# Graph attention and 30 FFN steps on one core: order of the residual subtraction, the statistics, the power and the products

### Which function is being tuned?

```python
x = x + gnn(layernorm(x), adj, gnn_W, gnn_a)      # graph attention, 4 heads, then ELU
x = x + ffn(layernorm(x), ln_w, ln_b, W, b)

def step(h, _):                                   # 30 times inside ffn
    h = h + 0.01 * jnp.tanh(h)
    h = h * jax.nn.sigmoid(h)
    h = _layernorm(h, ln_w, ln_b)
    h = jnp.einsum('bsc,dc->bsd', h, W) + b
```

### What was edited?

Three things are done in the FFN stage. DVE does `rest(m+2)` before `stats(m+3)` in each iteration. POOL does the pair's addition and power one slot later, so behind the tanh addition that it stood ahead of. TensorE makes the products of tiles 0 and 2 in the first half and of tiles 1 and 3 in the second, and in each half it goes through the six products with the tiles inside, so that every product goes to another bank than the one before it; it was one tile's six products after the other's.

```diff
             def slot(k, j, live):
-                if live(3) and (j - 3) % 2 == 1:
-
-                    n, u = k * UNITS + j - 3, (j - 3) % UNITS
+                if live(4) and (j - 4) % 2 == 1:
+
+                    n, u = k * UNITS + j - 4, (j - 4) % UNITS
                     pair = slice(u - 1, u + 1)
                     pool.wait_ge(f_bn, n + 1)
...
-            scan_slots(pool, SLOTS, UNITS, (0, 3), slot)
+            scan_slots(pool, SLOTS, UNITS, (0, 4), slot)
...
                 parts = [(g, w, c) for c in range(CB) for g, w in ((g_hi, w_hi), (g_hi, w_lo), (g_lo, w_hi))]
-                for t in tiles:
-                    for n, (g, w, c) in enumerate(parts):
+                for n, (g, w, c) in enumerate(parts):
+                    for t in tiles:
                         last = nc.tensor.matmul(ps[:, q + t // 2, t % 2 * C:(t % 2 + 1) * C],
                                                 g[:, r, t, c], w[:, c], start=(n == 0),
                                                 stop=(n == len(parts) - 1))
...
                 if live(4):
-                    multiply(m0, j - 4, range(UT // 2))
+                    multiply(m0, j - 4, (0, 2))
...
                 if live(4):
-                    multiply(m0, j - 4, range(UT // 2, UT)).then_inc(f_mm, 1)
+                    multiply(m0, j - 4, (1, 3)).then_inc(f_mm, 1)
...
+                        if not (isinstance(k, int) and k * UNITS + u + 2 >= SLOTS):
+                            rest(k * UNITS, u + 2)
                         if not (isinstance(k, int) and k * UNITS + u + 3 >= SLOTS):
                             stats(k * UNITS, u + 3)
-                        if not (isinstance(k, int) and k * UNITS + u + 2 >= SLOTS):
-                            rest(k * UNITS, u + 2)
```

### What does the profiler show before the change?

One profiled execution on the slowest core, in us unless ns is written; L12 is line 12 of the kernel. 1 busy time (PEld: TensorE's weight loads), 2 busy tenths in 40 slices (PEclk: granted clock), 3 DMA queues, 4 the chain that ended last, 5 costly groups with the idle time before them and its releaser, 6 DMA issues.

```text
span 4719.8 us, 107029 instructions
## 1 busy us (share of the span) xinstructions
PE 4465.0 (95%) x36300; PEld 4290.0 (91%) x36300; DVE 4478.8 (95%) x9464; ACT 3625.4 (77%) x5378; POOL 3690.2 (78%) x2704
## 2 busy tenths in 40 slices
PE   7898996999999988999999979999999799999998
PEld 6787786999999988999999979999999799999998
DVE  7999997999999999999999999999999999999999
ACT  5777775888888866888888858888888588888886
POOL 4676675888888867888888858888888588888886
PEclk8999997999999999999999989999999899999999
DMA  1222223000000001000000020000000100000001
GB/s 60 68 69 70 68 69 107 0 0 0 0 0 0 0 22 49 0 0 0 0 0 0 0 71 0 0 0 0 0 0 0 36 0 0 0 0 0 0 0 36
DMA packets 87702, 85.51 MB, mean 18 GB/s; under 512 B 4720, under 2 KB 87536, under 8 KB 87664
## 3 DMA queue, kind: packets, MB, share of 16 engines
q1 hardware_dynamic: 87664, 85.08, 5.6%
HBM read 51.51 MB, written 33.55 MB: 18 GB/s over the span
## 4 chain that ended last, share of the span: by engine, by line
PE 81%; DVE 11%; issue 7%; DVEq 0%; DMA 0%; ACT 0%; POOL 0%; SPq 0%; ACTq 0%; POOLq 0%
PE ps L488 56%; PE ps L506 20%; PE ps L519 3%; DVE x_sb L678 3%; DVE nmx L703 1%; DVE x_st L739 1%; PE ps L435 1%; DVE g_st L748 1%; DVE hn L723 1%; DVE state L813 1%; DVE mxl L698 1%; DVE x_sb L841 0%; DVE neg L731 0%; DVE st L803 0%; DVE state L784 0%
## 5 line engine op out<-in xcount | busy, mean ns | idle before, releaser
L379 POOL TENSOR_TENSOR state<-state,th 128x1024 f32<-128x1024 f32 x960 | 2308.5, 2405 | 417.4 <-ACT th L613 417.4
L488 PE MATMUL ps<-w_hi,g_hi 128*128 128x256 f32 x7680 | 2234.8, 291 | 1.5 <-DVE g_lo L793 1.5
L488 PE MATMUL ps<-w_lo,g_hi 128*128 128x256 f32 x7680 | 2149.6, 280 | 0.0
L488 PE MATMUL ps<-w_hi,g_lo 128*128 128x256 f32 x7680 | 2146.5, 279 | 0.0
L813 DVE SCALAR_TENSOR_TENSOR state<-ps,rstd,c_bc 128x256 f32<-128x256 f32 x3840 | 1592.4, 477 | 186.0 <-PE ps L488 158.6
L593 ACT ACTIVATE g_hi<-ps 128x1024 fp32r<-128x1024 f32 x960 | 988.1, 1029 | 838.4 <-PE ps L506 838.4
L488 PEld LDWEIGHTS ps<-w_lo,g_hi 128*128 128x128 f32 x7680 | 1460.8, 190 | 0.0
L488 PEld LDWEIGHTS ps<-w_hi,g_hi 128*128 128x128 f32 x7680 | 1457.3, 190 | 1.9 <-DVE g_lo L793 1.9
L488 PEld LDWEIGHTS ps<-w_hi,g_lo 128*128 128x128 f32 x7680 | 1457.1, 190 | 0.0
L803 DVE BATCH_NORM_STATS2 st<-state 128x6 f32<-128x512 f32 x1920 | 1270.2, 703 | 0.0
L506 PE MATMUL ps<-ident,state 128*128 128x128 f32 x7680 | 1032.3, 278 | 150.3 <-issue 78.5
(11 more groups left out here) (81 smaller groups left out, 2979.4 us busy)
## 6 DMA issues: line engine op xcount, KB each, us to landing
xin<-in_x SPq DMA_DIRECT2D x64, 256.0 KB, 2.7
xres<-in_x SPq DMA_DIRECT2D x64, 256.0 KB, 2.6
x_scratch<-xres SPq DMA_DIRECT2D x64, 256.0 KB, 2.2
x_sb<-x_scratch SPq DMA_DIRECT2D x32, 512.0 KB, 8.7
out<-x_sb SPq DMA_DIRECT2D x32, 512.0 KB, 2.9
gw<-in_L_gnn_W SPq DMA_DIRECT2D x1, 256.0 KB, 2.8
a_bc<-in_L_gnn_a SPq DMA_DIRECT2D x1, 256.0 KB, 4.2
adj_i<-in_adj SPq DMA_DIRECT2D x1, 256.0 KB, 4.4
```

Source lines behind the costliest of these rows:

```text
L379: nc.gpsimd.tensor_tensor(state[:, u], state[:, u], th[:, j % TR], ALU.add).then_inc(f_u, 1)
L488: last = nc.tensor.matmul(ps[:, q + t // 2, t % 2 * C:(t % 2 + 1) * C], g[:, r, t, c], w[:, c], start=(n == 0), stop=(n == len(parts) - 1))
```

### How long did it take before?

| | |
|---|---|
| median of 3 runs | 4726.58 us |
| lowest, highest | 4723.55, 4727.21 us |
| the profiled execution | 4721.57 us |
| its span | 4719.8 us |
| its mean granted TensorE clock | 0.974 |

### What did the forecast say?

The prediction took a two-slot loop between DVE's remainder and PE's transposes and products as the bound. A slot falling from 3.944 to 3.83 us over 928 slots saves 106 us, giving 4620 us, range 4570 to 4690.

### What happened to the run time?

New time over old: 0.9706, so faster.

The changed kernel takes 4588.65 us (median of 4 runs, 4582.60 to 4589.54) against 4726.88 us: ratio 0.9706, 95% interval 0.9690 to 0.9723. The forecast was 4620 in a range of 4570 to 4690. The profiled execution took 4582.60 us with a span of 4580.7 us, 139.1 us less than the span before.

What follows compares the result with a forecast made beforehand.

Steps and rivals of the forecast that it cites:

- The two-slot loop: Steady FFN slots: next state, statistics, remainder on DVE, then PE's transposes and products; 7.88 us, 6.64 with rests first.
- PE's own slot is 3.82 us: Steady slots: time PE needs for its 33 instructions without the 0.23 us wait, taken as the next limit.
- The power's loop: Next state, remainder, transposes, tanh, POOL's add and later power, back to next state: 15.22 to 15.29 us over four slots.
- three bounds that meet: Steady slots after the change: power's loop, DVE and PE within 0.07 us of one another, so 3.83 us a slot.
- a shift and not yet a price: DVE's next state waits 0.9 us for the later power, but its remainder still ends before PE wants to transpose.
- the fear that it was to cure: On POOL, the power left in place behind later statistics would hold up the tanh addition by 0.94 us.
- the 3.83 of the sum: Steady slot time forecast after the change, from 3.944: 0.114 less over 928 slots, 106 us.
- Products in turn change nothing: PE's 24 products a slot: changing bank at every product was counted as no gain or loss.
- The rivals that quicken, slow or throttle the products: PE's products: quicker pace 4593 us, chance 0.13; slower pace 4704 or 4834, chance 0.13; lower clock 4964, chance 0.02.
- No gain at the 32 slots of the batch ends: Of 960 slots, 32 are followed by an output of 2168 ns; no gain counted there, leaving 928.
- DVE's sum is unchanged there: Batch ends: DVE busy 171.78 of 180 us, its total work taken as unchanged, so no gain counted.
- turns quicken the products: Rival on PE: product pace falls by 0.005 us or more, the power's loop sets 3.80 a slot; 4593 us, chance 0.13.

Runs made afterwards that it cites:

- the kernel that isolates it: Kernel before the change with only POOL's addition and power for the pair moved one slot later: 4852.43 us, ratio 1.0270.

### Why was the prediction right, and where it was wrong?

- **The two-slot loop bounds the kernel; rests first opens it.** Right, and it is the whole of the steady gain: with rests first alone the slot goes from 3.945 to 3.792, beyond what all three parts reach together (3.826).
- **PE's own slot is 3.82 us.** Too high by 0.03. Kernels in which no wait of PE is listed show 3.792 tile by tile and 3.783 to 3.797 in turn. The slot that I measured, from 2008.07 to 2011.895, follows a wait of PE, and its products were 0.117 us apart in the first half; where PE never waits, the first half has 0.1145.
- **The power's loop closes at 3.81 to 3.82 us.** The loop and its length were right to 0.01 us (3.826 measured; 4.12 against 4.129 in the kernel that isolates it). But with PE's own pace at 3.79 it is not one of three bounds that meet: it binds alone. The step "a shift and not yet a price" is where I mis-sized it. The later power costs 0.038 to 0.043 us a slot, 33 to 37 us, and the fear that it was to cure, an addition held up by 0.94 us, costs nothing. That the 3.83 of the sum came within 0.004 of the measured slot is in part luck: the prediction has it as PE's own 3.82 and 0.01 more, and PE's own was 3.79.
- **Products in turn change nothing.** Right: 1.0004 (0.9994 to 1.0013) alone. The rivals that quicken, slow or throttle the products all fall: the granted clock of the steady stretches stayed at 1.00, and the pace at 0.113 to 0.118.
- **The pace and the clock.** The first half's pace with PE never waiting, 0.1145 us, stays above the estimate of 0.109 from the Trainium skill ("TensorE: Matmul & The Clock Gate", Back-to-back issue gap). The overlap of drain and fill that the Trainium skill describes (the same page, Step-by-step: what each phase is for) agrees with turns doing nothing (1.0004). The clock that swings as banks are cycled (the same page of the Trainium skill, A second HAM failure mode: psum-queue depth-cycling) is not seen here: with turns it is granted 1.00 in both stretches shown.
- **No gain at the 32 slots of the batch ends.** Wrong, and this is the step that left the forecast most of its 31 us too high. "DVE's sum is unchanged there" holds for the instructions and not for their durations: L841's mean of 2168 ns held 0.9 us of standing still, beside 1.23 in the minimum. The batch ends gave 23.2 us. What brings these is the power's move: where output and normalisation stand right behind the next state, a batch end takes 66.8 and 67.6 us with the power in its old place, and 59.1 and 54 with it moved. The 24 slots behind the batch ends gave 8.4 more, of which the sum held 24 x 0.114 = 2.7; here it is mostly the remainder's earlier place, since they take 100.9 us before, 95.5 and 94.0 with rests first and the power in its old place, and 92.5 after the whole change. The steady slots gave 868 x (0.1193 − 0.114) = 4.6 us more than the sum has. Between the kernel with rests first and turns and the changed one, the move loses 37 us in the steady slots (868 x 0.043) and wins 25 at the batch ends (3 x 8.5); the spans differ by 13.0 us (4567.7 and 4580.7), the medians by 16.
- The measured 4588.65 lies near the rival "turns quicken the products" (4593). That agreement means nothing: its mechanism did not happen.

### What carries over to other kernels?

When two engines are both at 95%, look for a loop between them that lasts several iterations. Add up its pieces from the timeline, and check that the sum is the period; then an instruction's place in an order is worth its duration, and a neighbour that is moved "to give it time" can close the next loop. Take an engine's own pace from a stretch in which it never waits. Compare the smallest and the mean duration of every instruction in the part that you call unchanged: where they differ by as much as L841's 1.22 and 2.17 us here, look for another engine in it, whose timing can move with the change.

### What did the runs show of the hardware?

- Two of the VectorE instructions with both ends in SBUF, the output and L784, stand still while a GpSimd addition of SBUF tensors runs: the output (L841, L848) takes 1.2 us or up to 3.2, L784's four 1.38 us, or 3.40 with one of them held up. In all kernels here the 92 outputs held up end 1.08 or 1.09 us behind the addition's end, and the 184 tiles of L784 held up end 0.15 or 0.16 behind it. This holds for L784 with its single tensor input too. L813 and L793, which read PSUM, take 0.48 and 0.95 us beside the same additions, and the statistics L803, which read one SBUF tensor and write a few values, 0.70.
- The standstill goes both ways. Where the output starts first, it is the addition that waits. These lines are from a batch end of the kernel with rests first and turns:

```profile
1714.66 1.23 DVE L841 SCALAR_TENSOR_TENSOR x_sb<-state,x_sb 128x1024 f32<-128x1024 f32 x1
1715.17 2.91 POOL L379 TENSOR_TENSOR state<-state,th 128x1024 f32<-128x1024 f32 x1
```

  The addition takes 2.91 us in place of 2.40 and ends 2.19 behind the output's end. 51 additions in four kernels are lengthened so, up to 3.35 us, and each ends 2.19 to 2.24 behind the output. The Trainium skill ("SBUF — State Buffer", SBUF: two separate sides) describes a port pair that VectorE and GpSimd lock for a whole instruction, whichever starts first; the traces agree, with the ends just given.
- TensorE's pace in the first half of the products is 0.1145 us in kernels where it never waits and 0.116 to 0.117 before. In the former, three slots of every eight are 0.08 us longer, at the product behind L519 (0.20 us in place of 0.12). No run here tells why.
